# Attention instances in alternating halves of the array's rows, with score and shifted-score matmuls issued in turn

**Profiler page.** How to read it: one execution, slowest core, us unless ns; L and a number is a source line. 1 busy time by engine, 2 the same in 40 slices (tenths; PEclk the granted TensorE clock), 3 DMA queues, 4 the chain that set the end, 5 groups by cost and what they waited for, 6 DMA issues and landing times.

```text
span 965.8 us, 25195 instructions
## 1 busy us (share of the span) xinstructions
PE 858.2 (89%) x7652; PEld 507.1 (53%) x7652; DVE 720.0 (75%) x1865; ACT 634.8 (66%) x1384; POOL 264.4 (27%) x412
## 2 busy tenths in 40 slices
PE   3686789999999999999999999999999997879995
PEld 2243355555555555555555555555555554534785
DVE  7684677878787877878787878787868685754666
ACT  2266367677777777777677777776776665646652
POOL 5203313232323242223232323223222123100233
PEclk9999699999999999999999999999999998989999
DMA  5415534434253433434334352524344222220011
GB/s 151 86 32 127 99 62 81 71 68 83 50 92 57 88 61 69 79 66 74 75 68 81 60 89 50 89 49 86 59 85 67 51 51 50 52 51 3 12 39 39
DMA packets 57878, 65.18 MB, mean 67 GB/s; under 512 B 7067, under 2 KB 51740, under 8 KB 53212
## 3 DMA queue, kind: packets, MB, share of 16 engines
q1 hardware_dynamic: 57826, 64.53, 35.2%
HBM read 42.69 MB, written 20.97 MB: 66 GB/s over the span
## 4 chain that ended last, share of the span: by engine, by line
PE 58%; DMA 20%; issue 6%; DVE 6%; ACT 4%; SPq 3%; POOL 2%; DVEq 1%; POOLq 0%; ACTq 0%
PE e_ps L730 17%; DMA qs<-shiftrow 16%; PE o_ps L748 15%; PE s_ps L720 13%; DMA ks<-part_scratch 3%; PE miscX L646 3%; SPq L393 2%; DVE rowmax L1061 2%; PE miscY L671 2%; PE miscX L711 2%; PE miscY L658 2%; ACT shiftrow L860 1%; ACT probs L847 1%; PE miscY L677 1%; PE miscX L702 1%
## 5 line engine op out<-in xcount | busy, mean ns | idle before, releaser
L1061 DVE TENSOR_REDUCE rowmax<-s_ps 128x2 f32<-128x512 f32 x768 | 515.8, 687 | 181.8 <-PE s_ps L720 175.0
L847 ACT ACTIVATE probs<-e_ps 128x512 f32<-128x512 f32 x768 | 445.4, 598 | 217.1 <-PE e_ps L730 212.0
L730 PE MATMUL e_ps<-qs,ks 128*128 128x256 bf16 x1536 | 299.9, 278 | 36.4 <-DMA qs<-shiftrow 31.8
L720 PE MATMUL s_ps<-ks,qs 126*128 126x256 bf16 x1536 | 301.5, 278 | 32.8 <-DMA ks<-part_scratch 25.2
L748 PE MATMUL o_ps<-probs,vext 128*32 128x256 f32 x3072 | 247.8, 395 | 0.1
L730 PEld LDWEIGHTS e_ps<-qs,ks 128*128 128x128 bf16 x1536 | 118.8, 99 | 180.5 <-ACT probs L847 85.1
L720 PEld LDWEIGHTS s_ps<-ks,qs 126*128 126x128 bf16 x1536 | 148.9, 100 | 66.2 <-DMA ks<-part_scratch 20.4
L748 PEld LDWEIGHTS o_ps<-probs,vext 128*32 128x32 f32 x3072 | 60.7, 108 | 82.6 <-issue 77.5
L355 POOL TENSOR_TENSOR rest<-qk,parts 128x512 f32<-128x512 f32 x46 | 54.0, 1174 | 137.2 <-ACT parts L880 137.2
L363 POOL TENSOR_TENSOR parts<-rest,parts 128x512 bf16<-128x512 f32 x46 | 53.3, 1158 | 3.7
L532 POOL TENSOR_SCALAR var_epsa<-mva 128x2 f32<-128x2 f32 x16 | 3.5, 222 | 155.1 <-DVE mva L1112 155.1
(11 more groups left out here) (127 smaller groups left out, 857.2 us busy)
## 6 DMA issues: line engine op xcount, KB each, us to landing
part_scratch<-parts SPq DMA_DIRECT2D x48, 384.0 KB, 2.6
qs<-part_scratch SPq DMA_DIRECT2D x48, 192.0 KB
ks<-part_scratch SPq DMA_DIRECT2D x48, 192.0 KB
qs<-part_scratch SPq DMA_DIRECT2D x48, 128.0 KB
ks<-part_scratch SPq DMA_DIRECT2D x48, 128.0 KB
qs<-part_scratch SPq DMA_DIRECT2D x48, 64.0 KB
ks<-part_scratch SPq DMA_DIRECT2D x48, 64.0 KB
qs<-shiftrow SPq DMA_DIRECT2D x192, 4.0 KB
```

Of the source, the lines that this page charges most:

```text
L720: last = pe.matmul(s_ps[h % 2][:, q * T:(q + 1) * T], qs[r][0:SHIFT, h, q * 128:(q + 1) * 128], ks[r][0:SHIFT, h, :], start=True, stop=True)
L730: last = pe.matmul(e_ps[h % 2][:, q * T:(q + 1) * T], ks[r][:, h, q * 128:(q + 1) * 128], qs[r][:, h, :], start=True, stop=True)
L847: act.activation(probs[:, h, :], e_ps[h % 2][:, :], ACT.Exp).then_inc(e_done, 1)
L1061: dve.tensor_reduce(rowmax[:, h // HALF, :, h % HALF:h % HALF + 1], s_ps[h % 2][:, :].rearrange("p (q n) -> p q n", q=QT), AX_X, ALU.max). ...
```

**Old kernel.**

| | before |
|---|---|
| median time of 3 runs | 974.31 us |
| span of the profiled execution | 965.8 us |
| TensorE matmuls busy | 858.2 us (89%) |
| VectorE busy | 720.0 us (75%) |
| ScalarE busy | 634.8 us (66%) |
| GpSimd busy | 264.4 us (27%) |
| TensorE waited for the shift rows' DMA | 31.8 us, 28 times |
| TensorE waited for the stacked heads' DMA | 25.2 us, 4 times |

**Computes.**

```python
# A, once per sequence
energy = einsum('bqhd,bkhd->bhqk', q, k)
attn = softmax(energy / sqrt(D), axis=-1)
out = einsum('bhqk,bkhd->bqhd', attn, v)
x = x + layernorm(out)
# B0 and B1: m = 0, 1
scores = einsum('mbhtk,mbhsk->mbhts', q, kk) / sqrt(KD)
ctx = einsum('mbhts,mbhsk->mbthk', softmax(scores), v)
mha_out = einsum('mbthk,mhkd->mbtd', ctx, mha_wo) + mha_bo
x = x + einsum('mbtd,bm->btd', mha_out, mha_probs)
# then norm, top 2 of 8 experts, gelu, and the last norm and sum
```

**Modification.** The rows of `qs` and `ks` that an instance uses are 0 to 49 or 64 to 113, by the parity of its place in the order; the scores use 48 rows of them and the shifted scores 50. The matmuls of the two kinds are issued alternately, one 128-row half of the queries (or keys) at a time. The six memsets that zeroed the buffers go, and the rows of ones are brought twice, to both places. To know the parity in the loop, its body holds two steps, and it runs five times.

```diff
-SHIFT = 126
+STACK = 48
+HALF_ROWS = 64
+UNROLL = 2
...
+def row_base(kind, k, off):
+    if known(k):
+        return HALF_ROWS * (PLACE[(kind, k + off)] % 2)
+    return HALF_ROWS * ((3 * (k.odd + off) + {"A": -4, "B0": 3, "B1": 4}[kind]) % 2)
...
-    with eng.Fori(*LOOP_STEPS) as k:
-        step(k)
+    first, end = LOOP_STEPS
+    with eng.Fori(0, (end - first) // UNROLL) as g:
+        for n in range(UNROLL):
+            step(LoopStep(UNROLL * g + (first + n), (first + n) % 2))
...
-                    sp.dma_start(qs[ring3(kind, k, off)][SHIFT + part:SHIFT + part + 1, half * HALF:(half + 1) * HALF, :],
+                    sp.dma_start(qs[ring3(kind, k, off)][top + part:top + part + 1, half * HALF:(half + 1) * HALF, :],
...
-                        sp.dma_start(dst[r][KD * c:KD * (c + n), :, :],
+                        sp.dma_start(dst[r][base + KD * c:base + KD * (c + n), :, :],
...
-                for q in range(QT):
-                    last = pe.matmul(s_ps[h % 2][:, q * T:(q + 1) * T], qs[r][0:SHIFT, h, q * 128:(q + 1) * 128],
-                                     ks[r][0:SHIFT, h, :], start=True, stop=True)
+                last = pe.matmul(s_ps[h % 2][:, q * T:(q + 1) * T], qs[r][base:base + STACK, h, q * 128:(q + 1) * 128],
+                                 ks[r][base:base + STACK, h, :], start=True, stop=True)
...
-                for q in range(QT):
-                    last = pe.matmul(e_ps[h % 2][:, q * T:(q + 1) * T], ks[r][:, h, q * 128:(q + 1) * 128],
-                                     qs[r][:, h, :], start=True, stop=True)
+                last = pe.matmul(e_ps[h % 2][:, q * T:(q + 1) * T], ks[r][base:base + STACK + 2, h, q * 128:(q + 1) * 128],
+                                 qs[r][base:base + STACK + 2, h, :], start=True, stop=True)
...
-                    if attend and real(k, attend[1]):
-                        shifted_scores(k, *attend, h)
-                    if maxima and real(k, maxima[1]):
-                        scores(k, *maxima, h)
+                    for q in range(QT):
+                        if attend and real(k, attend[1]):
+                            shifted_scores(k, *attend, h, q)
+                        if maxima and real(k, maxima[1]):
+                            scores(k, *maxima, h, q)
...
-            def clear(stack):
-                dve.memset(stack[:, :, :].bitcast(U32), 0).then_inc(zeroed, 1)
```

More of the change, by code:

```diff
@@ L124, with __init__, __add__, __rmul__ @@
 TENSOR_WORK["first B0"] = TENSOR_WORK["B0"]
+class LoopStep:
+    def __init__(self, k, odd):
+        self.k, self.odd = k, odd
+    def __add__(self, n):
+        return self.k + n
+    def __rmul__(self, n):
+        return n * self.k
 def known(k):
@@ L272, in sandwich_kernel @@
         passed = {e: sem(f"passed_{e}") for e in ("dve", "pool", "sp")}
-        zeroed = sem("zeroed")
         ones_in = sem("ones_in")
@@ L384, in ones_rows @@
             def ones_rows(i):
-                sp.dma_start(ks[i][SHIFT:SHIFT + 2, :, :], onerow[:, :].rearrange("p (h n) -> p h n", h=H)).then_inc(ones_in, 16)
+                for base in (0, HALF_ROWS):
+                    sp.dma_start(ks[i][base + STACK:base + STACK + 2, :, :],
+                                 onerow[:, :].rearrange("p (h n) -> p h n", h=H)).then_inc(ones_in, 16)
             def shift_rows(k, kind, off, half):
@@ L391, in shift_rows @@
                 wait(sp, shift_out, 2 * i + half + 1)
+                top = row_base(kind, k, off) + STACK
                 for part in range(2):
-                    sp.dma_start(qs[ring3(kind, k, off)][SHIFT + part:SHIFT + part + 1, half * HALF:(half + 1) * HALF, :],
+                    sp.dma_start(qs[ring3(kind, k, off)][top + part:top + part + 1, half * HALF:(half + 1) * HALF, :],
                                  shiftrow[part * HALF:(part + 1) * HALF, half, :]).then_inc(shift_in[half], 16)
@@ L407, in stack_heads @@
                 wait(sp, e_ready, 16 * (i - 2))
+                base = row_base(kind, k, off)
                 for c, n in RUNS:
                     for dst, first in ((qs, 0), (ks, 6 - n)):
-                        sp.dma_start(dst[r][KD * c:KD * (c + n), :, :],
+                        sp.dma_start(dst[r][base + KD * c:base + KD * (c + n), :, :],
                                      scratch[r, first:first + n].rearrange("c d h n -> (c d) h n")).then_inc(stacked[r], 16)
@@ L445, in _ @@
                 store_parts(0, "A", b)
-                sp.wait_ge(zeroed, 2 * b + 2)
                 stack_heads(0, "A", b)
             sp.wait_ge(onerow_set, 1)
-            sp.wait_ge(zeroed, 6)
             for i in range(3):
@@ L712, in work @@
                     last.then_inc(mix_ps, 1)
[L714 to L718, removed]
-                for q in range(QT):
-                    last = pe.matmul(s_ps[h % 2][:, q * T:(q + 1) * T], qs[r][0:SHIFT, h, q * 128:(q + 1) * 128],
-                                     ks[r][0:SHIFT, h, :], start=True, stop=True)
-                last.then_inc(s_ready, 1)
@@ L724, in shifted_scores, with scores @@
[L724 to L728, removed]
-                for q in range(QT):
-                    last = pe.matmul(e_ps[h % 2][:, q * T:(q + 1) * T], ks[r][:, h, q * 128:(q + 1) * 128],
-                                     qs[r][:, h, :], start=True, stop=True)
-                last.then_inc(e_ready, 1)
+            def scores(k, kind, off, h, q):
+                i, r, base = place(kind, k, off), ring3(kind, k, off), row_base(kind, k, off)
+                if q == 0:
+                    if h == 0:
+                        pe.wait_ge(stacked[r], 96 * (turn3(kind, k, off) + 1))
+                    wait(pe, s_max, 16 * i + h - 1)
+                last = pe.matmul(s_ps[h % 2][:, q * T:(q + 1) * T], qs[r][base:base + STACK, h, q * 128:(q + 1) * 128],
+                                 ks[r][base:base + STACK, h, :], start=True, stop=True)
+                if q == QT - 1:
+                    last.then_inc(s_ready, 1)
@@ new lines, in shifted_scores @@
+            def shifted_scores(k, kind, off, h, q):
+                i, r, base = place(kind, k, off), ring3(kind, k, off), row_base(kind, k, off)
+                if q == 0:
+                    if h % HALF == 0:
+                        pe.wait_ge(shift_in[h // HALF], 32 * (i + 1))
+                    wait(pe, e_done, 16 * i + h - 1)
+                last = pe.matmul(e_ps[h % 2][:, q * T:(q + 1) * T], ks[r][base:base + STACK + 2, h, q * 128:(q + 1) * 128],
+                                 qs[r][base:base + STACK + 2, h, :], start=True, stop=True)
+                if q == QT - 1:
+                    last.then_inc(e_ready, 1)
@@ L776, in _ @@
                     pe.wait_ge(row3_in, 16 * 3)
-                if slot[0] == "maxima A0":
-                    pe.wait_ge(zeroed, 6)
                 if slot[0] == "attend A0":
-                    pe.wait_ge(ones_in, 16 * 3)
+                    pe.wait_ge(ones_in, 16 * 6)
                     pe.wait_ge(const_in, 16 * 7)
@@ L1289, in run_slot @@
                             what(k, *args)
-            def clear(stack):
-                dve.memset(stack[:, :, :].bitcast(U32), 0).then_inc(zeroed, 1)
             for b in range(3):
[L1296 to L1302, removed]
+                for part in range(3):
+                    norm_x(0, b, part)
                 if b == 1:
@@ L1305, in _ @@
                         split_parts(0, "A", 0, n)
-                clear(ks[b])
             for slot in START:
```

**Outcome.** New time over old: 1.0929, so slower.

| | before | after |
|---|---|---|
| median time | 972.47 us (4 runs) | 1062.59 us (1056.60 to 1070.35, 4 runs) |
| ratio to before, 95% interval | | 1.0929 [1.0874, 1.0984] |
| span of the profiled execution | 965.8 us | 1062.0 us |
| mean granted clock of TensorE | 0.975 | 0.834 |
| TensorE waited for the shift rows' DMA | 31.8 us, 28 times | 58.9 us, 38 times |

What follows compares the result with a forecast made beforehand. TensorE was taken to set the pace, with a DMA loop nearly as long limiting the gain; 2.5 us per step times 16 steps gave 974 - 40 = 934 us, memset savings and shape switches about cancelling; range 893 to 970 us.

Steps and rivals of the forecast that it cites:

- 974 - 40 = 934 us: Whole kernel: 2.5 us less per step times 16 steps, 40 us, taken from 974 us.
- the 1.00 of the stretch that was read: TensorE's granted clock between 400 and 449 us in the kernel before, where it is busy 47.2 of 49.2 us.
- the way to the other side: TensorE idles in each slot, its clock falls again and again, time near 1000 us; slower by over 0.5%: 0.11.
- the gain of 2.5 us per step: Stretches outside the DMA waits, 22.2 of 50.0 us: half of at most 3 x 8 heads x 0.21 = 5 us.
- Each such pair overlaps: Score and shifted-score matmuls, in different halves of the array's rows and issued in turn, were expected to overlap.
- The 0.21 us less per head: TensorE's saving from overlapping pairs: 0.21 us per head, 3.4 us of an instance's 16.7 us.
- The DMA loop is nearly as long: Shift rows queue behind stacked heads, 9.3 and 9.2 us until head 8; three such stretches hold 27.8 of 50.0 us.
- about 870 us: Whole kernel, if the DMA loop yields too: VectorE's 40 us per step was said to bound the time there.
- 3 us at the start: Kernel start: the six memsets that go were to save perhaps 3 us.
- More switches of the array's shape: TensorE: extra shape switches were to take about as much as the memsets save, perhaps 3 us.

**Why the prediction was wrong.**

**The cause of the outcome.** The changed kernel takes 1062.59 us instead of 972.47 us because TensorE's clock is granted at the lower level (1.2 GHz) for about 353 us of its span, against 48 us before, and because engines pause once in each turn of the doubled loop body. Eight of the values' matmuls, which the change leaves alone, take 1.08 us at the lower level instead of 0.64 us at full clock. In the loop's main part, 33 slots of 16 heads, the 19 slots with time at the lower level (low time) took 79.5 us more than such slots did before; the 14 without took 2.9 us more. And the overlap, which works, gained next to nothing at full clock, since a loop of DMAs held the slots: the SyncE queue sends the stacked heads (768 KB of queries and keys of a later instance), and the shift rows (the row maxima that the shifted scores of heads 8 to 15 need) come behind them in the queue.

**The step that failed** is the sum "974 - 40 = 934 us". It went wrong in two of its terms.

The first is the clock, which the sum left at the 1.00 of the stretch that was read. The fall of the clock was named as the way to the other side and priced near 1000 us, but as unlikely (0.11), and it was put down to idling alone. Three things in the change feed it, and the runs mended or added each by itself:

- *Idle stretches.* TensorE, now faster, waits for the shift rows' DMA 58.9 us instead of 31.8 us, up to 3.3 us at a time, and the clock falls right behind such waits. With the stacked heads sent behind those shift rows, and nothing else altered, the wait was 9.3 us, the low time 191 us, and the kernel took 962.33 us in the median: 100 us came back. Of the three mendings this gave most, but not all of it by the clock, as the same edit also freed the DMA loop: three slots at full clock then took 45.9 us instead of 50.0 us. One of its four runs took 1127.04 us.
- *Few filled rows.* The changed matmuls use 48 or 50 rows where the old ones swept 126 or 128, most of them zeros. The old kernel with only those rows left out took 1406.44 us in the median, and 1194.96 us in its fastest run. The changed kernel with its halves filled to 62 and 64 rows by zeros took 1031.52 us: 31 us came back, although the waits were as long. The prediction put no price on leaving the zero rows out.
- *The doubled loop body.* It wasn't in the sum at all. The old kernel with the doubled body alone took 1011.70 us, 41 us more: engines pause for up to 5.6 us on instructions that wait for no other, the clock falls behind such pauses too, and code is fetched all through the loop (41 and 43 packets on the two instruction queues between 220 and 670 us, none before). That the pauses are waits for this code is likely and not shown. It is not needed for the loss: with rows chosen by kind, two slots of three overlapping and no doubled body, the kernel still took 1031.03 and 1033.13 us, although it waited for the shift rows for only 34.7 us.

The three don't add up. With the later sending and the filled rows together it took 948.76 us in the median, 2.2% less than the 970.54 us of the kernel before beside it, the doubled body still in it.

The second term is the gain of 2.5 us per step (three slots), 40 us in all. A step has three stretches from head 8 of a slot to the next sending of stacked heads, and only these could shrink. At full clock two of them went from 6.29 to 6.17 us and from 8.42 to 8.15 us. The third, 7.41 us, is never free of low time in the changed kernel; with the rows filled it is seen once at full clock, with 7.03 us. That is 0.8 us per step, or 12 us in 16 steps as an estimate, by which even at full clock the time would have been about 960 us.

**"Each such pair overlaps" was right.** Pairs start 0.01 us apart and follow one another after 0.12 us. The 0.21 us less per head came through nowhere in full: with the stacked heads sent later, three slots at full clock take 45.9 us instead of 50.0 us, that is 0.09 us less per head, with VectorE then busy for 17.63 of 20 us, and up to 2.0 of these 4.1 us may be the later sending alone.

**"The DMA loop is nearly as long" was right.** From the sending of the stacked heads to head 8 it is 9.29 us after the change, and 9.27 and 9.24 us before. But its consequence was drawn only halfway: that it would swallow part of the gain as waiting. It swallowed nearly all of it, and these waits start many of the low stretches; TensorE's spare time wasn't only lost but harmful.

**The bound of "about 870 us"**, for the case that the DMA loop yields too, doesn't follow from its own numbers: VectorE's 40 us in a step of 50.0 us would save 10 us in each of 16 steps, which ends near 815 us.

**"3 us at the start"** was small either way: the first score matmul starts at 27.89 us instead of 29.76 us.

**"More switches of the array's shape"** weren't measured by themselves.

What stays open is how the loss divides among the three exactly, since each was measured with the others present or absent, and why the kernel with fewer rows, and in one run that with the later sending, spread so widely. Open too is what the later sending would give the old kernel, without overlap or fewer rows; TensorE idles there for 2.0 us of each 50.0 us, some 32 us in 16 steps at most, an estimate, so the 948.76 us may owe as much to that as to the overlap.

**What to carry to other kernels.**

A saving on TensorE that only creates idle time is not neutral: look at what TensorE will wait for next, and take that wait away in the same change; here moving one group of DMAs behind another was worth 100 us. If another loop already holds the pace, free that loop first: the overlap gave 0.8 us per step behind it, and together with the later sending 4.1 us. Don't drop zero rows from matmuls without looking at the clock; their time didn't gain by it (at full clock one started every 0.11 us with 126 and 128 rows, and with 48 and 50 rows where they couldn't overlap). Count the code that a longer loop body adds, as it cost 41 us by itself.

**What the runs showed of the hardware.**

- The number of rows that matmuls use bore on the clock. The kernel with all instances in rows 0 to 49 had a clock of 0.50 in windows of 10 us in which TensorE was busy throughout, 160 us on end (500 to 660 us), where the kernel before, with 126 and 128 rows, had 1.00 at 47.2 us busy in 49.2 us. The stretch began behind waits of TensorE.
- With more rows filled a low stretch ended sooner: 5 us in the mean behind eleven waits of one kind with 62 and 64 rows, against 9 us with 48 and 50 rows.
- The recorded clock can be wrong: 1.00 on record with 102 matmuls in 20 us, where the kernel before has some 182 (1820 in 200 us). The pace of a group that the change doesn't touch is the cross-check.
- Matmuls in rows 0 to 49 and in rows 64 to 113 overlapped in full, with starts 0.01 us apart and 0.12 us from pair to pair.
- Doubling a loop's body raised the instruction fetches from 28 and 24 to 72 and 68 packets, and from none to 41 and 43 between 220 and 670 us, and brought pauses of up to 5.6 us in VectorE.
